# Hidden work ahead of the output steps, and low weights ahead of low rows, in a routed expert kernel

### Which function is being tuned?

```python
x = x + xattn(layernorm(x), ctx_1024)            # (16, 256, 256), 77 keys
xf = layernorm(layernorm(x)) * ln_g + ln_b                      
scores, idx = top_k(xf @ router_w, 2)            # of 8 experts, softmax over both
# for each expert, on the rows that were routed to it
x1 = h @ W1 + b1                                 # 256 -> 1024
x2 = clip(h @ W2 + b2, -20, 20)
hidden = clip(x1 * (x2 * sigmoid(x2)), -1e4, 1e4)
y = clip(hidden @ Wo + bo, -1e4, 1e4)            # 1024 -> 256
out += gate * y
```

### Which lines change?

In VectorE's tiles the low part of the next tile's rows is issued behind the low parts of the weights of the same step instead of ahead of them. In the endings of ScalarE and VectorE the hidden work of the first step (`late`) is issued ahead of the scaling and the clip of the last tile but one instead of behind them.

```diff
@@ ScalarE
             def ending(tiles):
                 for n in range(UNIT0[tiles], UNIT0[tiles] + LAG):
+                    late(n, UNIT0[tiles])
                     if n == UNIT0[tiles] and UNITS[tiles - 1] == LAG:
                         scale_out(tiles - 2)
-                    late(n, UNIT0[tiles])
                 scale_out(tiles - 1)
@@ VectorE, tile
                     n = UNIT0[j] + u
-                    if more and u == at_low:
-                        low_rows(j + 1)
                     if u:
                         for piece in splits(j, u - 1, more):
                             low_weights(*piece, more)
                     elif j:
                         for piece in splits(j - 1, UNITS[j - 1] - 1):
                             low_weights(*piece)
+                    if more and u == at_low:
+                        low_rows(j + 1)
                     late(n, UNIT0[j + 1])
                     clip_gate(n)
```

### Where does the old version spend its time?

The page is one execution under the profiler, slowest core; times in us unless marked ns, Lnnn a source line. Parts: engine busy times, 40 slices in busy tenths (PEclk is TensorE's granted clock), DMA queues, the critical chain, the costliest instruction groups (busy, mean ns, idle before and its releaser), DMA issues.

```text
span 970.4 us, 19262 instructions
## 1 busy us (share of the span) xinstructions
PE 915.9 (94%) x6200; PEld 816.6 (84%) x6200; DVE 744.3 (77%) x1763; ACT 659.9 (68%) x1336; POOL 408.1 (42%) x649
## 2 busy tenths in 40 slices
PE   5999999999998888899999999999999999999974
PEld 3788888888887776788998989899898998989974
DVE  2667877877896796888888888787877877869952
ACT  3657777776776674666777776867776767677841
POOL 3544577666767565313424050505214143051222
PEclk8889999999997999999999999999999999999987
DMA  5232243333246145545655555836818657266332
GB/s 143 54 63 40 54 97 73 72 78 90 57 109 198 42 156 211 152 144 139 170 164 157 171 121 190 233 100 180 293 28 233 238 137 248 103 180 223 91 68 24
DMA packets 132624, 129.16 MB, mean 133 GB/s; under 512 B 59984, under 2 KB 117408, under 8 KB 132384
## 3 DMA queue, kind: packets, MB, share of 16 engines
q1 hardware_dynamic: 119648, 110.36, 37.2%
q0 software_dynamic: 12864, 17.44, 9.8%
HBM read 102.01 MB, written 25.36 MB: 131 GB/s over the span
## 4 chain that ended last, share of the span: by engine, by line
PE 76%; DVE 7%; issue 6%; ACT 4%; POOL 2%; another core or an unknown queue 2%; DMA 1%; SPq 1%; DVEq 0%; POOLq 0%; ACTq 0%
PE bank L1909 34%; PE bank L1953 17%; PE bank L1769 4%; PE bank L1691 3%; PE bank L1709 3%; PE bank L1901 3%; PE bank L1746 2%; PE bank L1736 2%; PE bank L1878 2%; DVE maxes L1202 1%; PE bank L1941 1%; PE bank L1792 1%; DVE probs L1208 1%; PE bank L1797 1%
## 5 line engine op out<-in xcount | busy, mean ns | idle before, releaser
L841 POOL DMA_INDIRECT out_rows<-yo,token x68 | 115.3, 1696 | 396.0 <-ACT yo L1089 327.0
L1909 PE MATMUL bank<-xh,wh 128*128 128x512 f32 (+1 forms) x672 | 236.3, 352 | 7.5 <-DVE gate_in L1573 4.6
L1909 PE MATMUL bank<-xl,wh 128*128 128x512 f32 (+1 forms) x672 | 230.7, 343 | 4.3 <-issue 4.3
L1909 PE MATMUL bank<-xh,wl 128*128 128x512 f32 (+1 forms) x672 | 230.2, 343 | 0.0
L1549 DVE TENSOR_TENSOR wl<-raw,wh 128x1024 fp32r<-128x1024 f32 x126 | 152.7, 1222 | 12.6 <-ACT wh L1020 11.5
L1953 PE MATMUL bank<-wh,hh 128*128 128x256 f32 x512 | 146.8, 287 | 1.6 <-DVE yo L1608 0.8
L1909 PEld LDWEIGHTS bank<-xh,wh 128*128 128x128 f32 x672 | 129.3, 192 | 22.0 <-DVE gate_in L1573 7.2
L1953 PE MATMUL bank<-wl,hh 128*128 128x256 f32 x512 | 145.4, 284 | 0.6 <-issue 0.6
L1953 PE MATMUL bank<-wh,hl 128*128 128x256 f32 x512 | 145.4, 284 | 0.0
L1909 PEld LDWEIGHTS bank<-xh,wl 128*128 128x128 f32 x672 | 129.3, 192 | 19.1 <-issue 4.1
L1909 PEld LDWEIGHTS bank<-xl,wh 128*128 128x128 f32 x672 | 129.5, 193 | 11.6 <-issue 0.7
(11 more groups left out here) (188 smaller groups left out, 1890.7 us busy)
## 6 DMA issues: line engine op xcount, KB each, us to landing
raw<-in_W SPq DMA_DIRECT2D x42, 1024.0 KB
raw<-in_Wo SPq DMA_DIRECT2D x25, 1024.0 KB
whole<-in_W SPq DMA_DIRECT2D x8, 1024.0 KB, 7.0
xs<-in_x SPq DMA_DIRECT2D x32, 128.0 KB, 2.5
out_rows<-x SPq DMA_DIRECT2D x32, 128.0 KB, 1.8
shared<-z_rows SPq DMA_DIRECT2D x7, 520.0 KB
bo_row<-in_bo SPq DMA_DIRECT2D x25, 128.0 KB
k_blocks<-k_parts SPq DMA_DIRECT2D x128, 19.2 KB
```

Of the source, the lines that this page charges most:

```text
L841: e.indirect_dma_start(out=out, out_offset=bass.IndirectOffsetOnAxis(ap=token[j % 4][:, s:s + 1], axis=0), in_=yo[j % 2][:, s, :], in_offs ...
L1909: mm = e.matmul(ps[:, h * cols:(h + 1) * cols], ws[split_before(j) % 2][:, w, c, m * P:(m + 1) * P], xx[j % 2][:, c, 0:cols], start=(h == ...
```

### What were the times without the change?

| | before |
|---|---|
| median of 3 | 969.16 us (966.54 to 972.22) |
| profiled execution | 972.22 us, span 970.4 us |
| TensorE matmul busy | 915.9 us (94%) |
| VectorE busy | 744.3 us (77%) |
| ScalarE busy | 659.9 us (68%) |
| GpSimd busy | 408.1 us (42%) |
| chain that ended last | TensorE 76%, VectorE 7%, issue 6%, ScalarE 4% |

### What was predicted before the run?

The prediction took TensorE to set the pace in the expert stage. It counted 0 for the tiles and a probably returned 0.7 us in the ending, summing to 0 to -0.7 us of 969.16 us: 969.0 us, within 965.5 to 972.0.

### What happened to the run time?

Change in run time: +0.63%.

The changed kernel took 973.68 us by the median (968.19 to 981.61), the kernel before 968.68 us in the same session (961.82 to 976.37). The ratio is 1.0063, with a 95% interval of 1.0041 to 1.0087: 6.1 us slower (4.0 to 8.4).

What follows compares the result with a forecast made beforehand.

Steps and rivals of the forecast that it cites:

- TensorE sets the pace of the expert stage: Expert stage: reordering VectorE and ScalarE matters only by shortening or making a TensorE wait, or moving the tail behind the last matmul.
- At most 1.5 us of VectorE's time comes back: Tiles: low rows waited 1.5 us for ScalarE in all; at most that returns, off the path, counted as 0.
- a step early: Tiles: TensorE has its next tile's rows one step before needing them, so VectorE's regained time counts 0.
- The hidden work of the same step comes behind both in either order: Tiles: nothing is added, and hidden work follows the low rows and low weights in either order; no size given.
- the last low hidden part comes 0.7 us sooner: Ending: last hl about 0.7 us sooner, probably given back by clip, scaling and scatters some 2 us later; -0.7 to +1 us.
- the sum, 0 to -0.7 us: Whole kernel: 0 to -0.7 us of 969.16 us, under 0.1%.
- The way to a slower result: Last scatter held by 2 us, and first matmuls waiting for low rows 1.2 to 2.4 us later in some ten tiles: 976 us.

### Why was the prediction wrong?

The forecast was 969.0 us within 965.5 to 972.0, with 0.88 on no change; it came to 973.68 us, 0.63% slower.

**The main cause.** VectorE works out the low part (what is left of a value behind its rounded high part) of the next tile's rows and of its weights. Before, it took the rows first; the change takes them behind the weights. ScalarE makes the high rows first and the high weights 1 us later, so VectorE now waits for the later one (1.26 us where it waited 0.32 us), then does the weights, and only then the rows. In the short Q tiles of 128 rows, whose unit takes TensorE 3.2 us (one Q unit's matmuls start at 660.75 us, the next one's at 663.97 us) while VectorE has the next tile of 512 rows to prepare, the rows had been ready 0.93 us before TensorE took them. They came 1.92 us later, and TensorE, which waits for them ahead of the tile's first matmul, stood idle 1.1 us in front of four tiles: 4.4 us. The stretch of the expert stage from 404 us to 926 us, less two waits of TensorE for which the profile names no cause, grew by 6.80 us with the whole change, and by 4.69 us with the new order in the four Q tiles alone. With the rows computed twice there, each gap grew from 1.10 to 2.36 us, and the kernel took 983.64 us, 1.55% over before.

Point by point:

- *TensorE sets the pace of the expert stage, so the order matters only through a wait of TensorE or the tail.* Right: 5.76 of the 6.80 us are idle time in front of six matmuls of TensorE, 0.76 us more lie in the same tiles, and 0.28 us at the start of the fifth tile. The Trainium skill's Perfetto Trace Analysis (section Identifying the Most-Contended Engine and the one behind it, Optimization Strategy) says to find the gaps on the engine that limits and then what blocks it. The traces agree: the shares of busy time hardly moved (94% for TensorE in both), while the rows with idle time before them named the six places.
- *At most 1.5 us of VectorE's time comes back, counted as 0, since TensorE has its next tile's rows a step early.* This is the step that failed. Nothing came back: VectorE's idle time in front of the low weights rose from 12.6 to 25.9 us, because the operation that it now takes first is the one whose input comes last. That ScalarE, VectorE and GpSimd queues are strictly first in, first out is what the Trainium skill's PSUM — Partial Sum Buffer states (section Engine vs sequencer instructions); by that, an operation whose input is ready stands behind one whose input is not, and the trace agrees (1.26 us idle, with the high rows done 1 us before the wait ended). And "a step early" was not read for each kind of tile. The code computes the low rows in the last step but one of a tile of 512 rows (the first tile apart), but in the last step of a tile of 256 or 128 rows. Behind one of 256 rows they were still ready 3.95 us before TensorE took them (494.06 and 498.01 us); behind one of 128 rows it was 0.93 us.
- *The hidden work of the same step comes behind both in either order, so it is not touched.* Wrong in the first tiles. It stands behind a longer wait too. In the second and third tile TensorE waits for VectorE's product of gate and value, which comes behind the low weights and rows of its step. There VectorE now sits idle 0.84 us in front of the low weights, where it had no idle time before, and TensorE has new waits of 0.79 and 0.60 us. With the new order in the first three tiles alone the stretch grew by 1.81 us; the time of that kernel, 969.02 us against 969.12 us, can't show it. The forecast quoted TensorE's waits for VectorE's output step (0.8 us) and low hidden part (0.7 us) as the only ones and left out the one for the product, 0.6 us in the second tile, which pointed to this place.
- *In the ending the last low hidden part comes 0.7 us sooner, and the later scatter of the last tile but one gives it back, -0.7 to +1 us in all.* Right in mechanism, and within that range; but the sum, 0 to -0.7 us, took only its lower half, and the end came 0.71 us later. TensorE's wait of 0.71 us for it is gone, the clip and the scaling start 1.7 us later, and the last scatter, which waits for the earlier ones to land, is issued 0.71 us later than before. With the endings alone changed it was 0.65 us; with the tiles alone changed it was 0.01 us.
- *The way to a slower result: low rows that land 1.2 to 2.4 us later hold a tile's first matmuls in some ten tiles, 976 us.* This was the mechanism, with the delay in its bounds (1.92 us), but in four tiles and not ten, and the late scatter that was to add 2 us added 0.71. It was given 0.06, and no slack at a tile boundary was read to price it.

By the profiled runs the parts come to 7.5 us (6.80 in the stretch, 0.71 in the ending): the Q tiles 4.7, the first three tiles 1.8, the start of the fifth tile 0.3, the ending 0.7. That leaves out a wait of TensorE at the down product of the Q tiles, which the gap in front of it most likely makes good: it stood there once, for 0.24 to 1.04 us, in each of the four kernels with the old order behind Q tiles, and in none of the four with the new. With it left in, the Q tiles cost 4.3 us by the mean of these four, and the parts come to 7.1 us; the timed difference is 6.1 us (4.0 to 8.4). That this wait is for the third weight matrix on its way in is likely, since the code waits for that load there and the other inputs of the longest one (797.41 us) were ready by 795.32 us, but the profile names no releaser, and no run changed it. What stays open too is the ending's part in the time alone: 0.65 us is too little for these runs.

### What carries over to other kernels?

When two operations of one engine change places, ask which input is ready first and who waits for each result, and read the slack of each result at every kind of tile boundary: producer's end against consumer's start. A limiting engine without gaps doesn't say how close its inputs are; here the tight boundary was the one where a short tile prepares a long one, and 2 us of order turned 0.9 us of slack into 1.1 us of idle time, four times. A total of VectorE's waits says nothing about that, since the new wait may fall on another operation.

### What did the runs show that was not expected?

- A gap of TensorE cost more than its idle time. The matmuls behind it start 0.31 us apart (666.71 and 667.02 us), without a gap 0.23 us apart (667.19 and 667.42 us). The last of the four Q tiles with the tile of 512 rows behind it (from the last matmul of L1909 ahead of it to the last one in it) took 45.33 us before, with no idle time of TensorE in it, and 46.67 us after the change: 1.34 us for a gap of 1.09 us.
- One 65 us group ran at a granted clock of 0.97 while those around it had 1.00, and took 1.56 us longer with the same gaps: nearly as much as the first tiles' whole part of this loss. Single executions of the kernel before lay between 959.13 and 976.37 us, so effects under 0.3% were found here in the traces and not in the times.
